# Attention stage: x1 turned one batch later, adjacency loaded raw, mask made before the Laplacian

### Which function is being tuned?

```python
Wh = jnp.einsum('bnf,fo->bno', h, W)
s1 = Wh @ a1
s2 = Wh @ a2
e = s1[:, :, None] + s2[:, None, :]
e = jnp.where(e >= 0, e, ALPHA * e)
e = jnp.where(adj_matrix[None] == 0, -jnp.inf, e)
attention = jax.nn.softmax(e, axis=-1)
h_prime = jnp.einsum('bij,bjo->bio', attention, Wh)
...
alph = jax.nn.sigmoid(alpha_train)[:, None]
def euler_step(h, _):
    ax = jnp.einsum('nm,bmd->bnd', adj_mx, h)
    f = alph * 0.5 * (ax - h) + h @ w_eff - h + x0
    return (h + dt * f, None)
```

### What does the change do?

TensorE turns the normalised x1 of batch b - 3, not b - 2, in iteration b, behind the first two turns of probabilities; the step products move behind the third. The own rows move towards the end of the iteration. The adjacency is loaded into L itself, ahead of x1; VectorE makes the mask from it, and GpSimd then scales L by alpha in place. The diagonals of L, the statistics of batch 4 and the projections kept for batches 3 and 4 move into iteration 0. The alphas move from the setup into the attention, and the two output weights are scaled by ScalarE instead of VectorE.

```diff
--- before.py
+++ after.py
@@ -180,10 +179,10 @@
             def _(sp):
                 load_xt(sp, m, IN, 0)
                 load_x(sp, m, IN, 0)
+                for t in range(T):
+                    sp.dma_start(m.L[:, t, :], IN["adj"][t * P:(t + 1) * P, :]).then_inc(m.adj_loaded, 16)
                 load_x(sp, m, IN, 1)
                 load_xt(sp, m, IN, 1)
-                for t in range(T):
-                    sp.dma_start(m.NEGM[:, t, :], IN["adj"][t * P:(t + 1) * P, :]).then_inc(m.adj_loaded, 16)
                 load_x(sp, m, IN, 2)
                 load_xt(sp, m, IN, 2)
                 load_x(sp, m, IN, 3)
@@ -214,15 +213,13 @@
             def _(act):
                 for dst, src in ((W0[:, :], IN["L0_gnn_W"]), (A12[:, :], IN["L0_gnn_a"].rearrange("(k p) o -> p (k o)", k=2))):
                     act.dma_start(dst, src).then_inc(S("weights_loaded"), 16)
-                act.dma_start(AL[:, :], IN["L1_gnn_alpha_train"].rearrange("(t p) -> p t", p=P)).then_inc(S("alpha_loaded"), 16)
+                act.dma_start(m.SG[:, 0, :], IN["L1_gnn_alpha_train"].rearrange("(t p) -> p t", p=P)).then_inc(m.alpha_loaded, 16)
                 for dst, src in ((m.WO[:, :, :], IN["L0_ffn_W_out"].rearrange("(g p) n -> p g n", p=P)),
                                  (m.WL[:, :], IN["L0_ffn_W_lin"]),
                                  (m.NW[:, :], IN["L0_ffn_norm_w"].rearrange("(g p) -> p g", p=P))):
                     act.dma_start(dst, src).then_inc(m.out_w_loaded, 16)
                 act.wait_ge(S("turned"), 1)
                 act.activation(WT[:, :], b_turn[:, 0:128], ACT.Copy).then_inc(S("turned_copied"), 1)
-                act.wait_ge(S("alpha_loaded"), 16)
-                act.activation(m.SG[:, 0, :], AL[:, :], ACT.Exp, scale=-1.0).then_inc(S("alpha_exp"), 1)
 
             @block.tensor
             def _(pe):
@@ -352,9 +341,22 @@
                     pool.tensor_tensor(DG[u][:, :, :], m.IDENT[:, :].unsqueeze(1).broadcast_to([P, 2 * T, P]),
                                        halves.unsqueeze(2).broadcast_to([P, 2 * T, P]), ALU.mult).then_inc(S("s2_diagonal"), 1)
 
-                for b in range(5):
-                    x_rstd(b)
+                def laplacian(t):
+                    pool.tensor_scalar(m.L[:, t, :], m.L[:, t, :], m.SG[:, 1, t:t + 1], None, ALU.mult).then_inc(S("L_adj"), 1)
+
                 pool.tensor_copy(ONESR[:, :], m.ONES[:, :]).then_inc(S("ones_r"), 1)
+                x_rstd(0)
+                x_rstd(1)
+                pool.wait_ge(m.out_w_loaded, 16 * 3)
+                pool.tensor_scalar(m.NW[:, :], m.NW[:, :], float(INNER) ** 0.5, None, ALU.mult).then_inc(S("norm_w"), 1)
+                pool.wait_ge(S("alpha"), 4)
+                pool.wait_ge(S("mask_known"), 1)
+                laplacian(0)
+                laplacian(1)
+                x_rstd(2)
+                laplacian(2)
+                x_rstd(3)
+                laplacian(3)
                 for b in range(B + 2):
                     if 2 <= b <= B:
                         make_rstd(pool, m, S("stats1_kept"), b - 2).then_inc(S("rstd1"), 1)
@@ -362,6 +364,8 @@
                         make_rstd(pool, m, S("stats1_kept"), b - 1).then_inc(S("rstd1"), 1)
                     if b + 3 < B:
                         diagonal_s2(b + 3)
+                    if b == 0:
+                        x_rstd(4)
                     if b + 5 < B:
                         x_rstd(b + 5)
                     if 2 <= b:
@@ -460,10 +464,6 @@
                     dve.tensor_tensor(m.RAW[:, b * T:(b + 1) * T, :].rearrange("p q h -> p (q h)"),
                                       bank2(b)[:, 0:T * HEADS], DTB16[:, :], ALU.add).then_inc(S("dt_raw"), 1)
 
-                def laplacian(t):
-                    dve.wait_ge(m.adj_loaded, 16 * T)
-                    dve.tensor_scalar(m.L[:, t, :], m.NEGM[:, t, :], m.SG[:, 1, t:t + 1], None, ALU.mult).then_inc(S("L_adj"), 1)
-
                 def diagonal(t):
                     dve.wait_ge(S("L_adj"), t + 1)
                     diag = m.L[:, t, t * P:(t + 1) * P]
@@ -471,60 +471,66 @@
                                              op0=ALU.mult, op1=ALU.add).then_inc(S("L_known"), 1)
 
                 def no_edges():
-                    dve.wait_ge(S("L_adj"), T)
-                    dve.tensor_scalar(m.NEGM[:, :, :], m.NEGM[:, :, :], 0.0, NEG, ALU.is_equal, ALU.mult).then_inc(S("mask_known"), 1)
-
-                def out_weights():
-                    dve.wait_ge(S("wf_product"), 1)
-                    dve.wait_ge(m.out_w_loaded, 16 * 3)
-                    for g in range(2):
-                        dve.tensor_scalar(m.WF[:, g, :], b_o[1][:, 256 + 128 * g:384 + 128 * g], m.NW[:, g:g + 1],
-                                          float(INNER) ** 0.5, ALU.mult, ALU.mult).then_inc(S("wf_ready"), 1)
+                    dve.wait_ge(m.adj_loaded, 16 * T)
+                    dve.tensor_scalar(m.NEGM[:, :, :], m.L[:, :, :], 0.0, NEG, ALU.is_equal, ALU.mult).then_inc(S("mask_known"), 1)
+
+                def alphas():
+                    dve.wait_ge(S("alpha_exp"), 1)
+                    dve.tensor_scalar(m.SG[:, 0, :], m.SG[:, 0, :], 1.0, None, ALU.add).then_inc(S("alpha"), 1)
+                    dve.wait_ge(S("alpha"), 1)
+                    dve.reciprocal(m.SG[:, 2, :], m.SG[:, 0, :]).then_inc(S("alpha"), 1)
+                    dve.wait_ge(S("alpha"), 2)
+                    dve.tensor_scalar(m.SG[:, 1, :], m.SG[:, 2, :], 0.5 * DT, None, ALU.mult).then_inc(S("alpha"), 1)
+                    dve.wait_ge(S("alpha"), 3)
+                    dve.tensor_scalar(m.SG[:, 2, :], m.SG[:, 1, :], -1.0, None, ALU.mult).then_inc(S("alpha"), 1)
 
                 x_stats(0)
                 x_stats(1)
                 keep_wh(0)
-                for t in range(T):
-                    laplacian(t)
+                alphas()
+                no_edges()
+                dve.wait_ge(S("mask_known"), 1)
+                mask(0, range(T))
                 keep_wh(1)
+                tops(0)
                 x_stats(2)
+                mask(1, range(T))
                 keep_wh(2)
-                no_edges()
-                for t in range(T):
-                    diagonal(t)
-                dve.wait_ge(S("mask_known"), 1)
+                tops(1)
                 x_stats(3)
-                keep_wh(3)
-                mask(0, range(T))
-                tops(0)
-                out_weights()
-                mask(1, range(T))
-                tops(1)
-                x_stats(4)
-                dve.wait_ge(S("soon_loaded"), 16 * 4)
-                dve.tensor_copy(DTB16[:, :].rearrange("p (t h) -> p t h", t=T),
-                                m.DTB[:, :].unsqueeze(1).broadcast_to([P, T, HEADS])).then_inc(S("dt_bias"), 1)
                 for b in range(B + 3):
                     if b < B:
                         evacuate(b, 1)
-                    if b == 3:
-                        dve.wait_ge(S("dt_bias"), 1)
-                    if 3 <= b < B:
-                        keep_dt(b - 3)
-                    if b + 4 < B:
+                    if b == 0:
+                        keep_wh(3)
+                    elif b + 4 < B:
                         keep_wh(b + 4)
                     if b + 2 < B:
                         mask(b + 2, range(T))
                     if 1 <= b <= B:
                         update(b - 1)
+                    if b == 3:
+                        dve.wait_ge(S("dt_bias"), 1)
+                    if 3 <= b < B:
+                        keep_dt(b - 3)
                     if b == B:
                         stats(b - 1)
                         means(b - 1)
                         keep(b - 1)
                     if b + 2 < B:
                         tops(b + 2)
+                    if b == 0:
+                        x_stats(4)
+                        keep_wh(4)
                     if b + 5 < B:
                         x_stats(b + 5)
+                    if b == 0:
+                        for t in range(T):
+                            diagonal(t)
+                    if b == 1:
+                        dve.wait_ge(S("soon_loaded"), 16 * 4)
+                        dve.tensor_copy(DTB16[:, :].rearrange("p (t h) -> p t h", t=T),
+                                        m.DTB[:, :].unsqueeze(1).broadcast_to([P, T, HEADS])).then_inc(S("dt_bias"), 1)
                     if 2 <= b <= B + 1:
                         norm2(b - 2)
                     if 1 <= b < B:
@@ -626,36 +632,37 @@
                 for g in range(2):
                     mm = pe.transpose(b_o[1][:, 128 * g:128 * g + 128], m.WO[:, g, :], m.IDENT[:, :])
                 mm.then_inc(S("wo_turned"), 1)
+                spread_s2(1)
                 project(2)
                 pe.wait_ge(S("wo_copied"), 1)
                 for g in range(2):
                     mm = pe.matmul(b_o[1][:, 256 + 128 * g:384 + 128 * g], WOT[:, 128 * g:128 * g + 128], m.WL[:, :],
```

(57 more changed lines are left out.)

### Where does the old version spend its time?

How to read it: one execution, slowest core, us unless ns; L and a number is a source line. 1 busy time by engine, 2 the same in 40 slices (tenths; PEclk the granted TensorE clock), 3 DMA queues, 4 the chain that set the end, 5 groups by cost and what they waited for, 6 DMA issues and landing times. The chain is left out here.

```text
span 653.3 us, 15397 instructions; the slowest of 8 cores (648.7 to 653.3 us)
## 1 busy us (share of the span) xinstructions
PE 587.9 (90%) x4849; PEld 475.3 (73%) x4849; DVE 490.2 (75%) x1491; ACT 443.8 (68%) x923; POOL 388.8 (60%) x532
## 2 busy tenths in 40 slices
PE   3499898989975889999999999999998879996998
PEld 3398787879864667777777877787776357795776
DVE  3668877788868678999999999999987684923233
ACT  1388786878827878888898888888884233310564
POOL 3145463645331478999999999999999381501000
PEclk9779998999987899999999999999999789998799
DMA  8643211000000000000000000000000000000001
GB/s 231 164 116 83 68 50 42 2 3 2 2 1 24 14 5 12 12 12 12 13 12 12 11 12 7 7 12 12 13 9 2 2 1 1 2 2 1 1 4 29
DMA packets 17472, 16.54 MB, mean 25 GB/s; under 512 B 5320, under 2 KB 11440, under 8 KB 17392
## 3 DMA queue, kind: packets, MB, share of 16 engines
q1 hardware_dynamic: 15760, 15.29, 8.7%
q10 hardware_dynamic: 1632, 0.27, 0.3%
HBM read 12.67 MB, written 0.79 MB: 21 GB/s over the span
## 5 line engine op out<-in xcount | busy, mean ns | idle before, releaser
L1278 DVE SCALAR_TENSOR_TENSOR mb_conv<-mb_b_proj,conv_w,mb_conv 128x511 f32<-128x511 f32 (+1 forms) x141 | 104.2, 743 | 6.5 <-ACT mb_conv L1059 3.9
L580 PE MATMUL gat_b_o<-gat_wh,gat_probs_t 128*128 128x128 f32 x512 | 69.8, 279 | 1.2 <-ACT gat_probs_t L684 1.1
L580 PEld LDWEIGHTS gat_b_o<-gat_wh,gat_probs_t 128*128 128x128 f32 x512 | 63.2, 194 | 2.7 <-ACT gat_probs_t L684 2.1
L332 POOL TENSOR_TENSOR rstd<-rstd,minus_half 128x4 f32<-128x4 f32 x16 | 16.9, 1055 | 77.1 <-DVE rstd L429 77.1
L1228 POOL TENSOR_TENSOR mb_y_gated<-mb_y,mb_z 128x256 f32<-128x256 f32 x64 | 47.7, 746 | 16.4 <-DVE mb_y L1325 16.4
L1290 DVE TENSOR_TENSOR mb_seg_exp<-mb_seg_exp,mb_xh 128x512 f32<-128x512 f32 x64 | 52.6, 821 | 4.3 <-ACT mb_seg_exp L1092 4.3
L1199 POOL TENSOR_TENSOR mb_xdt<-mb_xh,dt 128x256 f32<-128x256 f32 x64 | 45.8, 715 | 16.1 <-ACT mb_xh L1104 16.1
L947 PEld LDWEIGHTS mb_b_y<-mb_xdt,mb_seg_exp 128*64 128x64 f32 x1024 | 40.5, 137 | 17.2 <-issue 15.3
L1203 POOL TENSOR_TENSOR mb_xd<-mb_xh,d_wide 128x256 f32<-128x256 f32 x64 | 52.8, 825 | 0.0
L1092 ACT ACTIVATE mb_seg_exp<-mb_b_seg 128x512 f32<-128x512 f32 x64 | 38.4, 600 | 18.9 <-PE mb_b_seg L911 18.7
L947 PE MATMUL mb_b_y<-mb_xdt,mb_seg_exp 128*64 128x64 f32 x1024 | 50.0, 228 | 0.0
(11 more groups left out here) (317 smaller groups left out, 1802.5 us busy)
## 6 DMA issues: line engine op xcount, KB each, us to landing
x_turned<-in_x_turned SPq DMA_DIRECT2D x16, 256.0 KB, 3.8
X<-in_x_rows SPq DMA_DIRECT2D x16, 256.0 KB, 4.8
mb_ct<-mb_xbc SPq DMA_DIRECT2D x16, 128.0 KB, 2.2
seg_rows_in<-cum_rows SPq DMA_DIRECT2D x128, 2.0 KB
neg_mask<-in_adj SPq DMA_DIRECT2D x4, 256.0 KB, 7.8
w<-in_L_ffn_W SPq DMA_DIRECT2D x2, 512.0 KB
seg_rows_in<-cum_rows SPq DMA_DIRECT2D x64, 4.0 KB
w<-in_L_ffn_Wo SPq DMA_DIRECT2D x1, 512.0 KB
```

The source lines that it names most:

```text
L580: mm = pe.matmul(b_o[u][:, t * P:(t + 1) * P], PT[t % 2][:, s, :], WH[b % RING][:, s, 0:128], start=(s == 0), stop=(s == T - 1))
L1278: op = dve.scalar_tensor_tensor(out=dst, in0=bank_of(b, k)[:, 0:N - back], scalar=m.CW[:, g, 3 - back:4 - back], in1=dst, op0=ALU.mult, op ...
```

### What were the times without the change?

| what | value |
|---|---|
| time, median of 3 (lowest to highest) | 655.24 us (654.75 to 655.78) |
| the profiled execution's own time | 655.11 us |
| span of the slowest core in it | 653.3 us |
| spans of the eight cores | 648.7 to 653.3 us |
| PE busy | 587.9 us, 90% of the span |
| DVE busy | 490.2 us, 75% |
| ACT busy | 443.8 us, 68% |
| POOL busy | 388.8 us, 60% |

### What was expected?

The prediction took TensorE, busy 44.6 of 50 us, to bound the loop; 655.2 less 5 us for the run-up and 5 us for the loop gave 645.2 us, range 638.5 to 651.5.

### What happened to the run time?

Faster: a run takes 2.5% less time than it did.

| | before | after |
|---|---|---|
| time, median of 4 | 655.51 us | 639.19 us |
| ratio, 95% interval | | 0.9748 (0.9726 to 0.977) |
| span of the slowest core, profiled execution | 653.3 us | 634.5 us |
| PE busy in 60 to 150 us of the slowest core | 81.19 of 90 | 89.72 of 90 |

The account below looks back on a forecast made before the run.

Parts of the forecast that it names:

- Turned one batch later, x1 is ready, and TensorE's wait for it goes: In the loop: normalised x1 is ready a whole iteration ahead, so TensorE's wait of 7.9 us in ten waits goes.
- Not all of that wait comes back; the loop gives 5 us: In the loop: of the 7.9 us wait for normalised x1, 5 us were counted as gain.
- VectorE, 80% busy in the loop, is close behind TensorE: In the loop: VectorE, busy 40.1 of 50 us, and its 17.9 us of waits for turned probabilities limit the gain.
- The run-up, with the mask made before the Laplacian, gives 5 us: Before the loop: first masking at 19 us, first turn of probabilities at about 30 instead of 35.4, a 5 us gain.
- The work ahead of the first turn was expected at half clock: Before the loop: two maskings, the spreads between them and the exponentials precede the first turn, at half clock.
- The tail after the last batch may lose half a microsecond: After the last batch: the chain of work stays as it was, with perhaps half a microsecond lost.
- The strongest case for a loss: Run-up and loop: late x1 removes the run-up gain, eight iterations lose some 0.3 us each; 658 us, slower given 0.07.

### Why was the prediction right, and where it was mis-sized?

Time and direction were right: 645.2 us was forecast, from 638.5 to 651.5, and 639.19 was measured. The sum under it, 5 us from the run-up and 5 from the loop, was not. That the time lies in the range, 0.7 us above its lower end, is in part luck: the 5 us of the run-up, which did not reach the time, made up for half of what the loop gave beyond its 5 us.

The main cause of the outcome is the loop. With the new order of the loop alone (x1 turned one batch later, own rows and step products moved, the run-up as before) the kernel took 639.26 us, as much as with the whole change (639.19). In the old order, TensorE's turn of the normalised x1 closed a ring with VectorE: from copying the second turned tile of probabilities through masks, update and statistics to the normalised x1, 8.27 us; then TensorE's turn, a mix and two turns before the next such copy, 2.2 us. The steady iterations took 10.45 to 10.55 us, with or without 1.5 us of own rows in them; only those with a stretch at half clock took 12.1. Feeding that turn from a constant, so that it waited for nothing and with nothing else moved, brought the kernel from 655.61 to 644.31 us, and the stretch from the first mix to the last from 148.1 to 135.3 us. The new order of the loop brought that stretch to 132.7. The other 2.6 us came with the new places of the own rows and of the step products: with the constant, in the old places, TensorE still waited 4.2 us at the own rows, in the new places no such wait is listed. Which of the moves gave them is not shown. Some 2.5 us more lie between 644.31 and 639.19; in the kept trace they are behind the attention, on a core with a lower granted clock (0.73 against 0.83 from 175 to 225 us), and their cause stays open.

Point by point:

- *Turned one batch later, x1 is ready, and TensorE's wait for it goes.* Right; 7.9 us in ten waits before, none listed after.
- *Not all of that wait comes back; the loop gives 5 us.* This is the step that failed: the loop gave 15.4 us from the first mix to the last (148.1 to 132.7 us with the new order of the loop alone). The 7.9 us of listed wait were taken as an upper bound and cut down, because VectorE was 80% busy. But in a ring the listed wait is only what is left over after TensorE's own work. On core 1, TensorE's listed waits in the loop fell by 10.2 us: 7.9 for x1, 1.7 at the own rows and 0.6 at copied tiles. Another 4.2 us had been counted as busy: the four turns of a batch followed VectorE's four operations one by one, 14.0 us in all against 9.8 after. That is 14.4 of the 15.5 us that core 1 gained from mix to mix (148.1 to 132.6).
- *VectorE, 80% busy in the loop, is close behind TensorE.* It is, but had room: from 73.1 busy us in 90 before (60 to 150 us, core 1) to 84.2 after (core 2), with TensorE at 89.7. Its waits for turned probabilities, 17.9 us, were in the main a symptom of the same ring: they fell to 8.7 with the turn fed from a constant, and to 8.6 with the change (core 2).
- *The run-up, with the mask made before the Laplacian, gives 5 us.* Its first part was right: masking started at 20.5 us (19 forecast), the first turn of probabilities came at 30.4 (30 forecast). The step to the kernel's time failed: with the new run-up and the old loop the kernel took 654.88 us, no gain outside its interval. The forecast took the first turn's head start for the kernel's; 3.5 us went at once into TensorE's wait for a projection that ScalarE kept late, as that work had been moved into iteration 0. The first mix was still 4.1 us earlier at the median core, but the cores spread, the loop got longer on most of them, and the slowest core sets the time. The work ahead of the first turn was expected at half clock; the last spread of scores there took 1.13 us and the first two turns 1.04, against 2.07 and 1.91 before, and the half clock came at the first mixes, behind that wait.
- *The tail after the last batch may lose half a microsecond.* It did not: from the start of the last mix to the last turn of x1 it is 7.6 us on core 2 both before (186.9 to 194.5) and after (170.8 to 178.4).
- *The strongest case for a loss: x1 arrives later than 14 us, and the turn waits for ScalarE's copy of the own rows; 658 us.* No such wait is among TensorE's after. The late x1 did occur: its statistics began at 14.9 us on the slowest core after, and on one core of the run with the new run-up and the old loop at 17.0, where the first mix came at 38.7 us, no earlier than before.

### What carries over to other kernels?

If iterations with different amounts of work have the same length, look for a ring through two engines and add up its parts; the wait printed on the busier engine is only the remainder, and no bound on what cutting the ring gives: here 7.9 us were printed, and 12.8 came back. Cut it by giving the consumer a place behind other work, and then look which wait ends last in the new order: here it was the one at the own rows, which share a bank with the step results, and the other moves of the loop gave another 2.6 us. A head start ahead of a loop is worth what it leaves on the slowest core.

### What did the runs show of the hardware?

Idle stretches of 2.0 us in TensorE were followed, in some places, by stretches at half clock. In the windows of the kernel before, core 1, the wait of 2.00 us that ended at 102.65 is followed by this:

```profile
104.50:107.50 3.00, 3.00 (x16) 3.00 (x15) 0.86 (x2) 2.40 (x6) 2.73 (x5) 0.50 0.02 5
```

Granted clock 0.50 is 1.2 of 2.4 GHz; eight turns took 1.91 us there, and 1.04 at full clock, and the iteration 12.1 us (from the turn at 102.65 to the next at 114.76) instead of 10.45. After the like wait that ended at 135.67 they took 1.04, so an idle stretch of this length was not always followed by the lower clock. The Trainium skill, "TensorE: Matmul & The Clock Gate", section "What's actually happening", has the engine at one of these two levels, and the windows at 0.50 and 1.00 agree.

With the normalisation moved ahead, a VectorE operation on 128 x 4 elements took 1.15 us instead of 0.17 when it began inside GpSimd's bias addition (106.03 to 107.30), and ended with it, at 107.32. The Trainium skill, "SBUF — State Buffer", section "Who interferes with whom", says that VectorE in a two-port mode and GpSimd exclude each other for a whole instruction, the later one blocking; the common end agrees with that. Whether VectorE was in such a mode here, no run shows.
